# Clearing blocks in DRAM one at a time, six blocks in the ring, one buffer for the first layer, and a new order of steps

**Profile.** One profiled execution on the slowest core, in us unless ns is written; L12 is line 12 of the kernel. 1 busy time (PEld: TensorE's weight loads), 2 busy tenths in 40 slices (PEclk: granted clock), 3 DMA queues, 4 the chain that ended last, 5 costly groups with the idle time before them and its releaser, 6 DMA issues.

```text
span 3807.8 us, 59995 instructions
## 1 busy us (share of the span) xinstructions
PE 3028.3 (80%) x16878; PEld 1579.6 (41%) x16878; DVE 2245.5 (59%) x5060; ACT 1918.8 (50%) x3210; POOL 1883.8 (49%) x1837
## 2 busy tenths in 40 slices
PE   1786777879797978969696978879697988559997
PEld 1454545544443444434343444434344444113332
DVE  2468778676756657666756657665757575412222
ACT  0333242365454636555454636554554645338885
POOL 0004153254554627365554627364454656656777
PEclk6888787899898989989898989989898998779998
DMA  9222332331515242242515142342514222224442
GB/s 224 59 55 62 88 84 69 84 85 48 147 53 141 60 116 77 83 119 64 125 51 141 60 123 72 99 102 67 122 56 126 60 77 61 75 69 129 131 109 63
DMA packets 520370, 346.00 MB, mean 91 GB/s; under 512 B 254685, under 2 KB 464356, under 8 KB 517984
## 3 DMA queue, kind: packets, MB, share of 16 engines
q1 hardware_dynamic: 457184, 260.61, 28.1%
q0 software_dynamic: 53760, 78.84, 6.2%
q10 hardware_dynamic: 9088, 2.47, 0.3%
HBM read 197.86 MB, written 147.47 MB: 91 GB/s over the span
## 4 chain that ended last, share of the span: by engine, by line
PE 43%; DVE 18%; issue 11%; ACT 9%; POOL 7%; DMA 6%; SPq 5%; DVEq 0%; POOLq 0%; ACTq 0%
PE psum L874 10%; PE psum L962 5%; POOL out L630 5%; PE psum L971 4%; PE psum L939 3%; DMA raw<-in_x 3%; SPq L481 3%; PE psum L897 3%; PE psum L916 3%; ACT xpad L707 3%; PE psum L932 2%; PE psum L1013 2%; POOL rows L624 2%; PE psum L1022 2%; DVE lnv L1148 2%
## 5 line engine op out<-in xcount | busy, mean ns | idle before, releaser
L630 POOL DMA_INDIRECT out<-o_sb,xb x624 | 679.9, 1090 | 955.4 <-DVE o_sb L1461 747.3
L624 POOL DMA_INDIRECT rows<-R,place_at x784 | 790.6, 1008 | 526.0 <-issue 507.5
L874 PE MATMUL psum<-xpad,conv_w 128*64 128x448 f32 x2688 | 546.1, 557 | 24.7 <-DVE R L1438 17.2
L778 ACT ACTIVATE h_sb<-psum,w2b 128x512 f32<-128x512 f32 x624 | 394.2, 684 | 238.7 <-PE psum L962 236.2
L962 PE MATMUL psum<-xts,w1b 64*128 64x512 f32 x1248 | 399.3, 720 | 92.4 <-ACT h_sb L778 63.9
L971 PE MATMUL psum<-h_sb,w2b 128*64 128x512 f32 x1248 | 370.8, 675 | 71.0 <-ACT h_sb L778 71.0
L861 PE MATMUL psum<-ident,raw 112*128 112x112 f32 x896 | 141.5, 314 | 275.6 <-DMA raw<-in_x 242.5
L1455 DVE TENSOR_TENSOR y_w<-psum,xb 128x512 f32<-128x512 f32 x156 | 107.0, 686 | 384.3 <-PE psum L988 383.6
L874 PEld LDWEIGHTS psum<-xpad,conv_w 128*64 128x64 f32 x2688 | 189.0, 140 | 340.8 <-issue 318.4
L630 POOL DMA_INDIRECT out<-o_sb,xpad x272 | 274.2, 1008 | 111.0 <-issue 87.8
L732 ACT COPY xpad<-psum 128x448 f32<-128x448 f32 x224 | 137.3, 642 | 346.1 <-PE psum L861 344.9
(11 more groups left out here) (231 smaller groups left out, 5644.4 us busy)
## 6 DMA issues: line engine op xcount, KB each, us to landing
rows<-filler SPq DMA_DIRECT2D x16, 3432.0 KB, 16.6
xb<-rows SPq DMA_DIRECT2D x156, 264.0 KB, 2.7
x_tok<-in_x SPq DMA_DIRECT2D x16, 1568.0 KB
w2b<-w2x SPq DMA_DIRECT2D x312, 65.0 KB
w1b<-w1x SPq DMA_DIRECT2D x312, 64.2 KB
xpad<-rows SPq DMA_DIRECT2D x68, 264.0 KB, 2.7
raw<-in_x SPq DMA_DIRECT2D x32, 448.0 KB
raw<-in_x SPq DMA_DIRECT2D x32, 440.0 KB
```

The source lines that it names most:

```text
L624: pool.indirect_dma_start(rows[:, :], bass.IndirectOffsetOnAxis(ap=place_at[:, j:j + 1], axis=0), R[:, j, :], None) \
L630: pool.indirect_dma_start(out_rows, bass.IndirectOffsetOnAxis(ap=block_rows[:, t, COL_ID:COL_ID + 1].bitcast(U32), axis=0), tokens[:, t, : ...
L778: act.activation(h_sb[:, i % 2, e, q, :], psum[:, HB0 + e, :], ACT.Gelu, bias=w2b[:, i, e, 2 * C + q:2 * C + q + 1]).then_inc(S["h_ready"], 1)
L874: ins = pe.matmul(dst[64 * i:64 * i + 64, 0:BL], conv_w[:, t, :], xpad[:, i, r0:r0 + ROWS, dx:dx + HW], start=(t == 0), stop=(t == 5))
```

**Old kernel.**

- median of 3 runs: 3804.73 us (3804.58 to 3805.43)
- profiled execution, its own time: 3809.89 us
- its span, first to last instruction: 3807.8 us
- busy: TensorE, VectorE, ScalarE, GpSimd: 3028.3, 2245.5, 1918.8, 1883.8 us
- DMA: 346.00 MB, mean 91 GB/s

**Task.**

```python
x = x + relu(conv3x3(groupnorm(x), k * 1.001 / (abs(k) + 0.001)))
t = tokens(x)
t = t + attn(layernorm(t))       # linear attention: K softmax over tokens, Q softmax over 8 channels, 8 heads
t = t + ffn(layernorm(t))        # mixture of experts
# ffn: logits = t @ Wg + bg; the two best of 8 experts, their logits through a softmax;
#      out = sum over the two of w_e * (gelu(t @ W1[e] + b1[e]) @ W2[e] + b2[e]);  W1[e] is 64 x 256
```

**Modification.**

- The clear of a turn becomes 13 steps `clear(k)`, spread over SyncE's list, one block each; the source is no longer `filler` in SBUF but the empty block `NO_BLOCK` in DRAM, and a row of the copy is 2112 bytes (four rows of the block) instead of 528. In turn 0 SyncE first clears `NO_BLOCK` from `filler`, waits for it (`first_cleared`), and then adds two or three of the 28 first blocks to each step.
- The ring holds six blocks, and loads run three ahead (`LEAD`), not two: the load for block i + 3 is issued at block i and waits until block i - 3 is stored. `EARLY` is 6.
- `h_sb` has one buffer. `gelu` waits for the second layer of block i - 1, no longer i - 2; in the tail a semaphore counts halves (`t_y_half`), and each half of gelu waits for that half of block k - 1.
- All places in the tables are new, and so is the order on each engine. SyncE: `b_ld(0) clear(0) raw_free(0,0) clear(1) b_ld(1) raw_free(0,1) clear(2) raw_free(1,0) b_ld(2) ... b_ld(10) clear(10) clear(11) b_ld(11) clear(12) tok`. TensorE begins a turn with `b_h0(0) yt(1) tx(0,0) b_xt(0) yt(2) tx(0,1) yt(3) b_h1(0) tx(0,2) b_y0(0) yt(4) b_yt(0) tx(0,3) yt(5) tx(0,4) yt(6) b_y1(0) b_h0(1) tx(0,5) b_xt(1) tx(0,6) tx(1,0)`; it was `b_h0(0) yt(3) yt(4) b_xt(0) b_h1(0) yt(5) b_y0(0) tx(0,0) b_yt(0) yt(6) tx(0,1) b_y1(0) tx(0,2) tx(0,3) b_h0(1) tx(0,4) tx(0,5) tx(0,6) b_xt(1) tx(1,0)`. VectorE has `route_c` at the end of the turn ahead of the last `b_yt` (it was behind the second `yt` of the next turn), `route_d` behind the third `yt`, and the `ln_x` and `ln_v` of the first layer norm ahead of `b_yt(1)`. GpSimd has `sc(0)` and `sc(1)` ahead of `b_sc(0)`.
- VectorE waits before each `q_max` until the subtraction of the group before is done.

```diff
-RING = 4
+RING = 6
+LEAD = 3
-EARLY, QUEUED = 7, 2
+EARLY, QUEUED = 6, 2
...
-SPAN = 688.6
+SPAN = 366.1
...
-    ("clear", ((),), 0, dict(sp=(67, 1.07))),
-    ("tx", GROUPS_OF_ROWS, 0, dict(pe=(36.9, 8.85), act=(32.1, 9.13))),
-    ("raw_free", ((0, 0), (0, 1), (1, 0), (1, 1)), 0, dict(sp=(96.1, 35.39))),
+    ("clear", tuple((k,) for k in range(OPENED)), 0, dict(sp=(5.9, 28.69))),
+    ("tx", GROUPS_OF_ROWS, 0, dict(pe=(2.8, 6.46), act=(6.4, 7.1))),
+    ("raw_free", ((0, 0), (0, 1), (1, 0), (1, 1)), 0, dict(sp=(33, 20.11))),
...
-    ("tok", ((),), 1, dict(sp=(-86.6, 3.41))),
-    ("yt", BATCHES, 1, dict(pe=(-27.6, 11.23), dve=(-2.5, 7.52))),
+    ("tok", ((),), 1, dict(sp=(-14.4, 4.08))),
+    ("yt", BATCHES, 1, dict(pe=(-2.6, 5.32), dve=(8.2, 4.78))),
...
-    ("route_c", ((),), 1, dict(dve=(698.8, 0.32))),
-    ("route_d", ((),), 1, dict(dve=(768.4, 3.9))),
+    ("route_c", ((),), 1, dict(dve=(350.8, 1.05))),
+    ("route_d", ((),), 1, dict(dve=(387.1, 1.76))),
...
-        h_sb = sb("h_sb", [128, 2, 2, 2, BLK])
+        h_sb = sb("h_sb", [128, 2, 2, BLK])
...
-                    if isinstance(n, int) and n == 0:
+                    if isinstance(n, int) and n == 0 and a[0] == 0:
                         sp.wait_ge(S["consts_dve"], 1)
                         load_raw(0, 0, 0)
                         load_raw(0, 0, 1)
                         sp.wait_ge(S["consts_pool"], POOL_CONSTS)
                         load_tok(0)
-                        clear(0, CLASSES)
-                        clear(NO_BLOCK, 1)
-                    clear(n * OPENED + CLASSES, OPENED)
+                        sp.dma_start(block_rows(NO_BLOCK, 1), filler[:, :].unsqueeze(1).to_broadcast([128, BT, RW])) \
+                            .then_inc(S["first_cleared"], 16)
+                        sp.wait_ge(S["first_cleared"], 16)
+                    if isinstance(n, int) and n == 0:
+                        for c in range(a[0], CLASSES, OPENED):
+                            clear(c, "first_cleared")
+                    clear(n * OPENED + CLASSES + a[0], "cleared")
...
+                return dst.rearrange("(p t) w -> p t w", t=BT)
+
+            def clear(k, cleared):
+                sp.dma_start(block_rows(k, 1), block_rows(NO_BLOCK, 1)).then_inc(S[cleared], 16)
...
-                if not (isinstance(q4, int) and q4 == 0 and i < 2):
-                    sp.wait_ge(*ring_done("o_stored", block_at(q4, i - 2), 2, 16 * BT))
+                if not (isinstance(q4, int) and q4 == 0 and i < RING - LEAD):
+                    sp.wait_ge(*ring_done("o_stored", block_at(q4, i + LEAD - RING), 2, 16 * BT))
                     sp.sem_inc(S["loading"], 1)
-                load_block(*block_at(q4, i + 2))
+                load_block(*block_at(q4, i + LEAD))
...
-                    pool.wait_ge(*at("cleared", n, 16 * 3))
+                    pool.wait_ge(S["first_cleared"], 16 * (CLASSES + 1))
+                    pool.wait_ge(*at("cleared", n, 16 * OPENED))
...
-                        act.wait_ge(*blocks_done("y_full", block_at(q4, i - 2), 1, 1))
+                        act.wait_ge(*blocks_done("y_full", block_at(q4, i - 1), 1, 1))
...
-                    if k >= 2:
-                        act.wait_ge(*tail_done("t_y_full", k - 2))
+                if k >= 1:
+                    act.wait_ge(S["t_y_half"], 2 * (k - 1) + q + 1)
...
-                        dve.wait_ge(*ring_done("w_in", block_at(turn_block(n + 2), QUEUED + 1), RING, 64))
+                        dve.wait_ge(*ring_done("w_in", block_at(turn_block(n + 2), QUEUED + LEAD - 1), RING, 64))
...
+                    dve.wait_ge(*at("qs_dve", n, 2 * b))
                     dve.tensor_reduce(q_max[:, :], q, AX.X, ALU.max).then_inc(S["qs_dve"], 1)
```

More of the change, by code:

```diff
@@ L100 @@
[L100 to L124, removed]
-    ("route_a", ((),), 1, dict(dve=(594.4, 2.95))),
-    ("rt", ((0,), (1,)), 1, dict(pe=(651.2, 0.96))),
@@ L139 @@
-BLOCK_STEPS = (("b_h0", dict(pe=0, act=0.08)), ("b_ev", dict(act=0.08)), ("b_h1", dict(pe=0.39, act=0.41)),
-               ("b_xt", dict(pe=0.25, act=0.32)), ("b_y0", dict(pe=0.45)), ("b_yt", dict(pe=0.52, dve=0.57)),
-               ("b_ld", dict(sp=0.54)), ("b_y1", dict(pe=0.66)), ("b_sc", dict(pool=0.77)))
+    ("clear", tuple((k,) for k in range(OPENED)), 0, dict(sp=(5.9, 28.69))),
+    ("tx", GROUPS_OF_ROWS, 0, dict(pe=(2.8, 6.46), act=(6.4, 7.1))),
+    ("raw_free", ((0, 0), (0, 1), (1, 0), (1, 1)), 0, dict(sp=(33, 20.11))),
@@ new lines @@
+    ("ln_x", tuple((0, b) for b in range(NB)), 1, dict(dve=(39.4, 2.38))),
+    ("ln_sq", tuple((0, b) for b in range(NB)), 1, dict(act=(54.9, 4.25))),
+    ("ln_v", tuple((0, b) for b in range(NB)), 1, dict(dve=(46.9, 3.53))),
+    ("ln_r", ((0,),), 1, dict(dve=(73.8, 8.51))),
+    ("ln_c", tuple((0, b) for b in range(NB)), 1, dict(dve=(78.7, 6.45))),
+    ("k", BATCHES, 1, dict(pe=(99, 5.43), dve=(92.8, 6.24))),
+    ("qv", HALVES, 1, dict(pe=(103.5, 3.28), act=(112.5, 3.05), dve=(95.8, 4.38))),
@@ new lines @@
+    ("out", BATCHES, 1, dict(pe=(189.8, 4.95), dve=(187.1, 5.02))),
+    ("ln_m", tuple((1, b) for b in range(NB)), 1, dict(dve=(189.3, 5.52))),
+    ("ln_x", tuple((1, b) for b in range(NB)), 1, dict(dve=(189.5, 5.66))),
+    ("ln_sq", tuple((1, b) for b in range(NB)), 1, dict(act=(204.3, 3.81))),
+    ("ln_v", tuple((1, b) for b in range(NB)), 1, dict(dve=(199.8, 4.74))),
+    ("ln_r", ((1,),), 1, dict(dve=(230, 1.33))),
+    ("ln_c", tuple((1, b) for b in range(NB)), 1, dict(dve=(230.6, 5.03))),
@@ new lines @@
+    ("route_d", ((),), 1, dict(dve=(387.1, 1.76))),
+    ("queue_a", ((),), 1, dict(dve=(402, 1.12))),
+    ("qt", ((),), 1, dict(pe=(421.4, 3.1))),
+    ("queue_b", ((),), 1, dict(dve=(424.4, 2.13))),
+    ("ids", ((),), 1, dict(pool=(302.2, 7.89))),
+    ("sorted", ((),), 1, dict(pool=(375.5, 0.06))),
+    ("sc", tuple((j,) for j in range(J)), 1, dict(pool=(394.8, 2.88))),
+)
+BLOCK_STEPS = (("b_h0", dict(pe=0, act=0.18)), ("b_ev", dict(act=0.35)), ("b_h1", dict(pe=0.44, act=0.76)),
+               ("b_xt", dict(pe=0.18, act=0.56)), ("b_y0", dict(pe=0.52)), ("b_yt", dict(pe=0.63, dve=0.74)),
+               ("b_ld", dict(sp=0.07)), ("b_y1", dict(pe=0.92)), ("b_sc", dict(pool=0.97)))
@@ L464, in pre, with block_rows @@
                         load_raw(n + i, 1 - i, part)
[L466 to L472 removed]
+            def block_rows(k, blocks):
+                if isinstance(k, int):
+                    dst = rows[k * BLK:(k + blocks) * BLK, :]
+                else:
+                    dst = rows[bass.ds(k * BLK, blocks * BLK), :]
+                return dst.rearrange("(p t) w -> p t w", t=BT)
+            def clear(k, cleared):
+                sp.dma_start(block_rows(k, 1), block_rows(NO_BLOCK, 1)).then_inc(S[cleared], 16)
             def load_raw(n, i, part):
@@ L507, in begin @@
                 all_scattered(sp, FIRST_TURN - 2)
-                load_block(0, 0)
-                load_block(0, 1)
+                for i in range(LEAD):
+                    load_block(0, i)
             def blk(name, q4, i, n, slot):
@@ L971, in outputs @@
                     ins = pe.matmul(psum[64 * e:64 * e + 64, YB, :], w2b[:, i, e, C * q:C * q + C],
-                                    h_sb[:, i % 2, e, q, :], start=(q == 0), stop=(q == 1))
+                                    h_sb[:, e, q, :], start=(q == 0), stop=(q == 1))
                 if q == 1:
```

75 lines of the change are left out of this document (37 added, 38 removed).

**Outcome.** The kernel now needs 7.5% less time.

The changed kernel takes 3514.96 us (median of 4 runs, 3508.52 to 3525.21), the kernel before 3804.65 beside it: a ratio of 0.925, 95% interval 0.9218 to 0.9281, or 290 us less. The profiled execution is the slowest of the four, 3525.21 us with a span of 3523.1; runs of one kernel differ by some 10 us to either side, and a difference of that size between two profiles says nothing.

A forecast was written before the change was run, and what follows sets the result against it. The large clear ahead of the `raw` load was taken to bound the kernel, leaving TensorE waiting. Turns 6 to 15 -160, head -28, turns 1 to 5 -18, 16 and 17 -10, tail +2: -214, 3590 us median, range 3525 to 3705.

The forecast's parts named there:

- The bound: TensorE's waits for `raw` behind the large clear, 16.3 us each in turns 6 to 15; its part from 1694 hardly shortens.
- Turns 6 to 15: Ten turns: one block ahead of the picture's load, plus order's cover, saves 16 us a turn, 160 in all; bounds 6 and 22.
- the 3 to 5 us that the clock was to give back: Turns 6 to 15: TensorE's clock, low after the idle gap, was to return 3 to 5 us a turn.
- Turns 1 to 5: Five turns with 29.9 us of waits for `raw`, mostly load latency: 18 us saved together, bounds 0 and 40.
- Turns 16 and 17: Earlier scatters and a ring of six cut TensorE's 63 us of waits for `xb`: 10 us saved, bounds +5 and -30.
- tail: One `h_sb` buffer: ScalarE's copies of `tail_x` still fit by 0.1 us; 2 us lost, bounds 0 and 7.
- head: SyncE waits for one filler block instead of the first clears, so pictures arrive earlier: 28 us saved, bounds 10 and 38.
- smaller waits: Clear issues on SyncE and new waits on VectorE, `queue_b` and GpSimd: taken as nothing, 4 us at most.
- take the picture's place: Rival, 16%: VectorE's in-order list bounds the turns next, only 6 us a turn gained, 3700 us as a median.
- The small transfers: Rival, 13%: each copy holds SyncE's queue 2.7 us; 8 of 16 us a turn come back, 11 in the head, 3700.
- The slow copy: Rival, 4%: DRAM-to-DRAM copies fill the DMA engines; break-even 11.7 us a copy, at 13 us the time is 3970.
- What would show it: Signs: `raw` waits under 4 us, turn about 196, no 0.58 clock, head waits under 25, SyncE under 1, tail period 5.3.

The follow-up runs named there:

- e1: Kernel before with only the large clear replaced by 13 one-block copies a turn, order, ring and buffers as before: 3652.7 us, ratio 0.9624.
- e6: Kernel before with the new order and the 13 copies, but ring of four, lead of two and two `h_sb` buffers: 3677.3 us, ratio 0.9697.
- e7: Changed kernel with the step tables (order) of the kernel before, keeping ring of six, lead three, one `h_sb` buffer and copies: 3633.8 us, ratio 0.9564.
- e5: Kernel before with only the new order and VectorE's new wait; large clear, ring of four and two `h_sb` buffers stay: 3749.5 us, ratio 0.989.
- e12: Changed kernel with GpSimd's `qn` multiplications listed earlier and, in the head, first-block copies moved behind the pictures' loads: 3475.3 us, ratio 0.9145.
- e2: Changed kernel with the clear alone undone: one large clear a turn from SBUF, new order and ring kept: 3568.1 us, ratio 0.9405.
- e14: Changed kernel with one large clear a turn from SBUF and GpSimd's `qn` multiplications listed earlier: 3561.8 us, ratio 0.9333.

**Why the prediction was right or wrong.**

**The bound.** Right: the waits for `raw` were there to be had, and are gone. TensorE's second half of the turn did not get shorter: its convolutions in turn 9 took 101.4 us before and 102.4 after, from the start of the first matmul to the start of the last.

**Turns 6 to 15.** The total lies inside its bounds (19.5 us a turn; 6 to 22), its make-up doesn't. The prediction put 16 on the copies and the order's cover. The copies alone gave 12.3 (e1). The cover is real: the remaining 4.2 us of `raw` go with order and ring. But the new lists also cut the waits for gelu's results, from 100.3 us in e1 (53.7 + 46.6) to 54.7 in the profile after, and those for results of VectorE (`R`, `keys`, `ctx_m`) from 40 us to 5, against which new ones came, 27.5 us at QT and 14 more for `xts`. Of the 195.3 us of the stage 162.8 are the waits for `raw`; the other 32 are the balance of waits that the sum did not have. And the 3 to 5 us that the clock was to give back are not there: TensorE's busy time in the turn is the same to 0.1 us at a clock of 0.94 as at 0.91. The slow matmuls behind the gap are gone, but others, like the one at 1490.16, are slow in their place.

**The step that failed** is that order and ring were priced apart: the order in turns 6 to 15 as cover for `raw` alone, the ring in turns 16 and 17 alone ("so of 63 I take only 10"), because in the earlier trace rows it is there that TensorE waits for rows. That is how the old order used it. The new order puts the load at the start of a block, with a store two blocks back still under way: without the ring it is slower than the old one (e6 above e1), with it 119 us faster (e7 to after). The ring is worth 107 us in turns 6 to 15 (2031.8 to 1925.2) and 40 in turns 16 and 17. In turns 6 to 15 the order by itself cuts TensorE's waits for gelu's results to 35.9 us (e6), while the ring by itself leaves them at 103.1 (e7); but it brings 123.0 us for rows and 47.5 for `x_tok`, and the ring takes these away. The sum had neither the gain nor the cost. The prediction costed the order's new places for SyncE one by one, `raw`, `tok`, the clears, but not `b_ld`, which moved from 0.54 to 0.07 of a block. It has the longest waits on that engine, in the kernel before too (1386.1 us in e6, 992.4 after):

```profile
SPq L527 <- DMA out<-o_sb,xb: 1350.0, 123, 33.7
```

Why the new lists shorten the waits for gelu's results is not shown step by step.

**Turns 1 to 5.** -44.6, beyond the bound of 40. The term was built on the 29.9 us of waits for `raw` alone; the copies alone brought 4 us (e1), the order alone, with the large clear, 37.6 of the 44.6 (e5). TensorE's waits in turns 1 to 5 of e1:

```profile
PE psum L897 <- DVE conv_y L1180: 40.8, 4, 11.3
PE psum L869 <- DMA raw<-in_x: 26.4, 5, 5.7
```

and after:

```profile
PE psum L899 <- DVE conv_y L1181: 24.1, 4, 7.7
PE psum L871 <- DVE x_tok L1378: 18.6, 6, 5.5
```

19 us for `raw` (26.4 to the 7.8 above), 17 for VectorE's `conv_y` and 12 for its `ln_x` go; 9.5 more than in e1 are waited for `x_tok`, and 14 for `queue`. VectorE's busy share did not forbid it: 581 us of the 812 before, it had idle time to lose.

**Turns 16 and 17, tail, head, smaller waits.** -19.6 against -10, within -30: the ring (e7: 21). The tail is +5.9 in all, +8.1 from its first to its last first-layer matmul, against +2: the margin of 0.1 us was negative, and 0.11 us a block times 68 is 7.5, at the upper bound of 7. The head is -31.1 against -28, with the steps at the places forecast. Nothing shows from the smaller waits.

**The range.** The terms' own misses are 3 + 27 + 35 + 10 - 4 = 71 us. The lower end took the better bounds of turns and head only, and "not quite in full": turns 1 to 5 and 16 to 17 came out better at the same time, the first by the order, the second by the ring.

**The rivals.** VectorE did not take the picture's place; GpSimd did in part, half a turn later, and cost 36.6 us (e12). The small transfers did not cost their time in the turns: a copy lands in 5.8 us, beyond the bound of 2.7, but what is behind it isn't held that long. In the head, where three or four copies stood ahead of each picture load, they did cost some: with most of them moved away the head is 6.0 us shorter (e12). The Trainium skill, "DMA: Bandwidth & Descriptors", section "Rules for kernel authors", says to coalesce many small transfers into one large one. As advice it didn't hold here: 13 transfers of 264 KB do better than one of 3432 KB in every pair of runs (e1 and before, e6 and e5, after and e2, e12 and e14). What counted here is what stands behind a transfer: the next load held SyncE 9.93 us behind the large clear and 0.35 us behind a copy. The estimate of 2.6 us a copy came from the fixed time and the bandwidth that the same page of the Trainium skill fits to DMAs issued by GpSimd. The trace has 5.8 for these copies of SyncE. The slow copy stayed under its break-even of 11.7 us: the longest took 10.6 us to land, just over the 10 that was to be a sign of this rival, and the DMA share of the turn is 0.37 of 191.3 us against 0.36 of 212.2, so the copies take no more of the DMA engines than the clear did.

**What would show it.** The waits for `raw`, 0.35 us at the picture's load and the head's 22.2 us came as written; the turn is shorter than written (191.3 us, not about 196), and in steps of 10 us the clock from 1440 to 1500 is nowhere under 0.80. The tail's period did not come. None of it could have shown the ring's part: the list had no line for a wait that the change itself would bring and remove.

**What to carry to other kernels.**

Where a change brings a new order and a deeper buffer together, look for the step of the new order that needs the buffer: price the order first with the old depth, step by step on the engine that waits longest. A large transfer on an in-order queue is priced by what is queued behind it. When a wait goes, ask which other engine's list is late by nearly as much; here a few multiplications listed ahead of scatters were worth another 37 us in ten turns.

**What the hardware showed that was not expected.**

- A copy of 264 KB within DRAM lands in a median of 5.8 us, a load of the same bytes into SBUF in 2.7; nearly twice as many copies (444 instead of 236) land in 6.5 us, and the time is 4 us in 3515 longer, within the scatter.
- The granted clock rose from 0.91 to 0.94 over the turn, and TensorE's busy time stayed at 173.8 us: four matmuls that take 1.13 us at the higher level still took 2.08 in a turn without the 15.7 us gap, behind a wait of 2.87 us.
- At the start SyncE waited 10.3 us for one block of 264 KB from SBUF, queued behind the first pictures (issued at 14.27, going on at 25.28).
